# A masked and a plain 4096 x 4096 product on 8 cores: VectorE's program of the masked block pairs in another order

## The chip, the cores and the metric

One Trainium2 chip, one program on its 8 cores. Each core holds 1024 of the 8192 rows of the activations and all weights stream past it. The time is device microseconds of the slowest core. Cores 0 to 3 are one die, 4 to 7 the other.

## The reference, cut to what matters

```python
# data (2, 4096, 4096), weight and W_base (4096, 4096), mask of 0 and 1 in blocks of 32 x 32
block_mask = mask.reshape(128, 32, 128, 32).astype(float32).sum(axis=(1, 3)) > 0
w_masked = weight * repeat(repeat(block_mask, 32, 0), 32, 1)
x = x + einsum('bsk,nk->bsn', layernorm(x), w_masked)          # first product
h = layernorm(x)                                               # second product
combine = renormalised top 2 of softmax(h @ W_router.T)        # 8 experts
x = x + h @ W_base.T + b_base + 2.0 * lora(h, A, B, combine)
```

The layernorm isn't applied ahead of the product: the product of the raw x is corrected with the weight's column sum times the row's negative mean (`nbc`) and scaled by the row's 1/deviation (`rbc`).

## The kernel before, in words

A core works on transposed data: 32 tiles of 128 features by 1024 rows lie in SBUF as `X` (bf16), those of the result of the first product as `X1`. The first product needs 32 weight tiles of 128 x 4096, each of which gives one tile of X1. Tile 2p gives feature tile p, tile 2p+1 feature tile p + 16.

**Masks.** Every weight tile has a mask tile `MK` of 128 x 4096. VectorE folds it in halves, five additions from 2048 columns wide to 128 (`reduce_mask`, L457 to L466); TensorE adds the result over the partitions with a fixed matrix (`block_sums`, L833); VectorE compares that with zero (`compare`, L596) and multiplies the weight tile in place (`multiply`, L602; `mask_weights`, L488 and L491, ahead of the block form). There are two mask slots and four weight slots. POOL issues all loads in one order: two masks, then two weight tiles; a mask load waits until the fold of the tile two before has ended, a weight load until TensorE is done with the tile four before.

**The first 8 tiles** (loop over n, NW = 8) are plain products of 32 steps with three matmuls of 344 columns each (L819). VectorE evicts each (`evict1_psum` L526, `evict1_sum` L531 and L532) and also forms sums of blocks of X (`x_sums(1)` to `x_sums(4)`, the fourth at L644).

**The block form** (pairs p = 4 to 15, two weight tiles each) splits weights and X in 2 x 2 blocks and forms some of the four quarters C11, C22, C12, C21 of the result by a scheme with seven products instead of eight. It needs sums of weight blocks (`masked_sums` L616 to L618, `masked_sum4` L625), for those k from `k_first(p) = max(6, p - 2)` to 15; for the other k, whose blocks of X have been overwritten or were never summed, all eight products are made. So pairs 4 to 8 have the same matmuls, and with each later pair one k more is done in full. TensorE's order in a pair is: product 2 (its first 16 steps), product 1 (waits until VectorE has evicted C21 of the pair before, semaphore `mAf`), the rest of product 2, U2, product 5, `block_sums(2p+2)` (the even one), the rest of C22, the statistics of finished X1 tiles, product U3, the first part of C12, `block_sums(2p+3)` (the odd one), the rest of C12, C21. In the first block pair, p = 4, product 1 comes first. ScalarE copies four of the partial results out of PSUM (L392, L395, L398, L400) and squares X1 tiles for the statistics (L382). All share the buffer `fb`: `m11`, `mu2`, `m12`, `m22`, and `m21` on the same place as `mu2`. `m11`'s last column, `cs1`, holds the column sum of the upper tile, bank 1's last, `cs2`, that of the lower one.

VectorE's order in pair p before: fold mask 2p+2; `masked_sum4`; C11 in `m11` (L675, L677, L648, L649); compare and multiply 2p+2; fold mask 2p+3; C22 in part (L686, L689); compare and multiply 2p+3; `masked_sums(p+1)`; C12 (L696, L698, `x1_part`); and, once TensorE has ended the pair, C21 and C22 (L702, L704, twice `x1_part`). `own` gives an instruction a count of semaphore sDv and waits for it, so that the next instruction of VectorE starts when this one's result is written. The order is written out by hand; no planner is at work.

Behind the 16th pair VectorE forms T1 to T4, the sums of X1 for the second product, and 16 pairs of that follow with the same scheme on all of k.

Of the kernel before, what the change touches and what calls it, by code (L numbers as in the profile page):

```python
# [10 lines left out]
ALU = mybir.AluOpType  # L11
# [8 lines left out]
NWB = 4  # L20
NXC = 16
HT = NT // 2
# [12 lines left out]
def build_core_program():  # L35
# [10 lines left out]
    with ExitStack() as ctx:  # L46
# [167 lines left out]
        mDf = e(nc.semaphore("masked_c22_bank_free"))  # L214
        mAf = e(nc.semaphore("masked_c21_banks_free"))
# [136 lines left out]
        def prog_scalar(a):  # L352
# [33 lines left out]
            for p in range(PW, HT):  # L386
                m = p - PW + 1
                squares(2 * p - 2)
                a.wait_ge(mP1, m)
                if p == PW:  # L390
                    a.wait_ge(sX1, NW)
                a.activation(halves(m11), duo(0, 1), AF.Copy).then_inc(mP1c, 1)  # L392
# [3 lines left out]
                squares(2 * p - 1)  # L396
                a.wait_ge(mP5, m)
                a.activation(m12, bank(4), AF.Copy).then_inc(mP5c, 1)  # L398
                a.wait_ge(mU3, m)
# [48 lines left out]
        def prog_vector(v):  # L448
            dv = 0

            def own(ins):
                nonlocal dv
                ins.then_inc(sDv, 1)
                dv += 1
                v.wait_ge(sDv, dv)

# [150 lines left out]
            def masked_sums(p):  # L607
# [5 lines left out]
                if p > PW:  # L613
                    v.wait_ge(mU2, p - PW)
                    v.wait_ge(mP5, p - PW)
# [31 lines left out]
            def x1_part(ap, n, cols, shape):  # L647
                own(v.tensor_tensor(ap, ap, shape(rbc[:, cols]), op=ALU.mult))  # L648
                return v.tensor_tensor(shape(X1[:, tile_of(n), cols]), ap, shape(X[:, tile_of(n), cols]), op=ALU.add)  # L649

            for n in range(3, NW):
# [4 lines left out]
                if n < 7:  # L656
                    x_sums(n - 2)
            mask_weights(NW + 1)
            evict1_psum(NW - 1)
            masked_sums(PW)  # L660
            evict1_sum(NW - 1)

# [3 lines left out]
            for p in range(PW, HT):  # L666
                m = p - PW + 1
                last = p == HT - 1
                cs1, cs2 = m11[:, 2 * EC - 2:2 * EC - 1], bank(1)[:, EC - 2:EC - 1]
                if not last:  # L670
                    reduce_mask(2 * p + 2)
                masked_sum4(p)
                v.wait_ge(mP2, m)
                v.wait_ge(mP1c, m)
                v.tensor_tensor(halves(m11), halves(m11), duo(*acc_b), op=ALU.add).then_inc(mBf, 1)  # L675
                v.wait_ge(mBf, m)
                own(v.scalar_tensor_tensor(data(m11), halves(nbc[:, H1]), cs1, data(m11), op0=ALU.mult, op1=ALU.add))  # L677
                v.wait_ge(mP5, m)
                x1_part(data(m11), 2 * p, H1, halves)
                if not last:  # L680
                    compare(2 * p + 2)
                    multiply(2 * p + 2)
                    reduce_mask(2 * p + 3)
# [545 lines left out]
```

## Time and profile before

| | |
|---|---|
| median of 3 runs | 954.91 us (953.52 to 955.24) |
| the profiled execution | 957.95 us, span of its slowest core 956.4 us |
| spans of the cores, 0 to 7 | 954.6, 955.2, 956.4, 956.2, 953.9, 951.5, 954.0, 952.6 us |
| granted clock, mean of a core | 0.988 to 0.995 |
| busy: TensorE matmul, VectorE, ScalarE, POOL | 94%, 68%, 15%, 9% of the span |
| chain that ended last | PE 72%, DVE 11%, DMA 7%, issue 5%, another core or an unknown queue 5% |
| the stretches of the first product on core 2 | tiles 0 to 7 until 193.9 us, block pairs until 526.8 us |

The page is of core 2, the slowest. In all rows PE is TensorE, DVE VectorE, ACT ScalarE, POOL GpSimd. A line of a timeline is: start in us from the span's start, duration in us, engine, line of the kernel, operation, what it writes and reads, shape, count, and in brackets the idle time before it with the instruction whose end released it. A matmul's end is modelled: the next one starts before it.

### The profile page before, as it was taken

The page shows a single profiled execution, that of the slowest core. Times are in us where ns is not written, and L with a number is a line of the kernel's source. Part 1 is how long each engine was busy: PE and PEld are TensorE (multiplying, and loading weights), DVE is VectorE, ACT ScalarE, POOL GpSimd, SP SyncE. Part 2 cuts the span into 40 slices and gives each one's busy share as a digit, 9 for nine tenths or more (in the row PEclk, how much of TensorE's full clock was granted, in tenths as well). Part 3 has the DMA queues.
Part 4 walks back from the last instruction along what each step waited for, and adds up shares of the span by engine and source line. Part 5 has one row for each costly group of instructions (what it writes and reads, how often), then busy time and mean ns, then how long its engine had stood idle before and what let it go on. Part 6 is the DMA issues. An engine that isn't in the chain of part 4 may idle for free.

```text
span 956.4 us, 16859 instructions; the slowest of 8 cores (951.5 to 956.4 us)
## 1 busy us (share of the span) xinstructions
PE 895.6 (94%) x6714; PEld 630.0 (66%) x6714; DVE 650.1 (68%) x874; ACT 141.0 (15%) x192; POOL 83.9 (9%) x123
## 2 busy tenths in 40 slices
PE   0659799989999999999999999999999999999997
PEld 0215566667766666677766777777777777777775
DVE  4012688888888888988873898655656566665564
ACT  0643000011101111111011220111111010100110
POOL 5200111001101100011000000000000000000000
PEclk9979999999999999999999999999999999999999
DMA  9999999999999999999955728677787777777741
GB/s 133 166 166 154 170 170 169 164 165 146 151 150 154 150 159 157 159 159 156 148 89 69 104 27 158 127 126 131 135 136 136 133 127 117 128 122 125 129 102 45
DMA packets 42973, 129.31 MB, mean 135 GB/s; under 512 B 2960, under 2 KB 7312, under 8 KB 42896
## 3 DMA queue, kind: packets, MB, share of 16 engines
q0 software_dynamic: 31344, 111.16, 78.9%
q1 hardware_dynamic: 11552, 17.08, 5.2%
q8 instruction: 54, 0.88, 0.4%
q14 instruction: 23, 0.19, 0.1%
HBM read 222.60 MB, written 16.78 MB: 250 GB/s over the span
## 4 chain that ended last, share of the span: by engine, by line
PE 72%; DVE 11%; DMA 7%; issue 5%; another core or an unknown queue 5%; DVEq 0%; POOL 0%; POOLq 0%
PE pbanks L939 21%; PE pbanks L930 14%; PE pbanks L929 14%; PE pbanks L934 8%; PE pbanks L935 8%; PE pbanks L819 7%; DMA W<-w_in 7%; DVE MK L460 2%; DVE fb L648 1%; DVE W L602 1%; DVE MK L461 1%; PE pbanks L839 1%; DVE W L491 1%; DVE MK L462 1%
## 5 line engine op out<-in xcount | busy, mean ns | idle before, releaser
L929 PE MATMUL pbanks<-X,W 128*128 128x258 bf16 x1096 | 245.0, 271 | 4.1 <-DVE fb L704 3.4
L930 PE MATMUL pbanks<-X,W 128*128 128x258 bf16 x1096 | 245.1, 274 | 0.0
L939 PE MATMUL pbanks<-X,W 128*128 128x512 bf16 x748 | 168.9, 379 | 0.0
L819 PE MATMUL pbanks<-X,W 128*128 128x344 bf16 x864 | 137.9, 318 | 23.6 <-DMA X<-xt_in 20.1
L934 PE MATMUL pbanks<-X,W 128*128 128x256 bf16 x648 | 144.6, 273 | 0.0
L935 PE MATMUL pbanks<-X,W 128*128 128x256 bf16 x648 | 144.5, 273 | 0.0
L819 PEld LDWEIGHTS pbanks<-X,W 128*128 128x128 bf16 x864 | 84.5, 100 | 72.7 <-issue 30.6
L939 PEld LDWEIGHTS pbanks<-X,W 128*128 128x128 bf16 x748 | 72.1, 98 | 78.9
L929 PEld LDWEIGHTS pbanks<-X,W 128*128 128x128 bf16 x1096 | 107.4, 98 | 20.2 <-issue 5.4
L930 PEld LDWEIGHTS pbanks<-X,W 128*128 128x128 bf16 x1096 | 104.9, 96 | 16.0
L460 DVE TENSOR_TENSOR MK<-MK 128x2048 bf16<-128x2048 bf16 x32 | 39.0, 1219 | 57.1 <-DMA MK<-mk_in 57.1
L934 PEld LDWEIGHTS pbanks<-X,W 128*128 128x128 bf16 x648 | 63.4, 98 | 17.0 <-issue 5.1
L581 DVE TENSOR_TENSOR MK<-W 128x2048 bf16<-128x2048 bf16 x16 | 19.6, 1225 | 79.0 <-DMA W<-w_in 79.0
L935 PEld LDWEIGHTS pbanks<-X,W 128*128 128x128 bf16 x648 | 63.4, 98 | 11.9
L382 ACT ACTIVATE fb<-X 128x1024 bf16<-128x1024 bf16 x32 | 33.7, 1054 | 247.9 <-DVE X L649 162.3
L939 PE MATMUL pbanks<-X,MK 128*128 128x512 bf16 x256 | 57.8, 379 | 0.0
L930 PE MATMUL pbanks<-X,MK 128*128 128x258 bf16 x256 | 57.7, 274 | 0.0
L929 PE MATMUL pbanks<-X,MK 128*128 128x258 bf16 x256 | 57.7, 271 | 0.0
L350 POOL DMA_DIRECT2D W<-w_in x32 | 22.9, 714 | 384.8 <-PE pbanks L939 294.0
L602 DVE TENSOR_TENSOR W<-W,mb 128x4096 bf16<-128x4096 bf16 x22 | 50.4, 2292 | 3.8 <-DVE mb L596 3.8
L296 POOL DMA_DIRECT2D MK<-mk_in x32 | 23.0, 720 | 323.1 <-DVE ms L466 319.7
L939 PEld LDWEIGHTS pbanks<-X,MK 128*128 128x128 bf16 x256 | 25.0, 98 | 26.9
(183 smaller groups left out, 1013.5 us busy)
## 6 DMA issues: line engine op xcount, KB each, us to landing
W<-w_in POOLq DMA_DIRECT2D x32, 1056.0 KB, 12.4
MK<-mk_in POOLq DMA_DIRECT2D x32, 1024.0 KB, 13.7
W<-w_in POOLq DMA_DIRECT2D x30, 1024.0 KB, 17.6
yt_out<-fb SPq DMA_DIRECT2D x40, 256.0 KB, 9.4
X<-xt_in POOLq DMA_DIRECT2D x16, 512.0 KB, 39.0
yt_out<-XE SPq DMA_DIRECT2D x24, 256.0 KB, 12.3
W<-w_in POOLq DMA_DIRECT2D x8, 256.0 KB, 52.7
W<-a_in POOLq DMA_DIRECT2D x1, 1024.0 KB, 10.6
```

Source lines behind the costliest of these rows:

```text
L296: g.dma_start(MK[:, n % 2, :], mk_in[tile_of(n)], max_dma_last_dim=8192).then_inc(sM[n % 2], 16)
L350: g.dma_start(W[:, i % NWB, :], w2_in[j // 2 + HT * (j % 2)], max_dma_last_dim=8448).then_inc(sW[i % NWB], 16)
L382: a.activation(sq[:, n % 2, :], X1[:, tile_of(n), 0:T], AF.Square).then_inc(sQ1, 1)
L460: own(v.tensor_tensor(m[:, 0:2048], m[:, 0:2048], m[:, 2048:4096], op=ALU.add))
L581: own(v.tensor_tensor(S1, a21, a22, op=ALU.add))
L602: v.tensor_tensor(w4, w4, mb[:, n % 2, :].rearrange("p (k j) -> p k j", j=4).unsqueeze(2) .broadcast_to([128, NT, 32, 4]), op=ALU.mult).th ...
L819: ins = t.matmul(piece(slot, c), lhs(i, kt), src[:, kt, PC * c:PC * (c + 1)], start=start, stop=stop, skip_group_check=True)
L929: t.matmul(bank(acc[0])[:, 0:EC], lw, row[:, 0:EC], start=start, stop=stop, skip_group_check=True)
L930: return t.matmul(bank(acc[1])[:, 0:EC], lw, row[:, TH // 2:TH // 2 + EC], start=start, stop=stop, skip_group_check=True)
L934: t.matmul(bank(acc[0])[:, 0:TH // 2], lw, row[:, 0:TH // 2], start=start, stop=stop, skip_group_check=True)
L935: return t.matmul(bank(acc[1])[:, 0:TH // 2], lw, row[:, TH // 2:TH], start=start, stop=stop, skip_group_check=True)
L939: return t.matmul(bank(acc), lw, row, start=start, stop=stop, skip_group_check=True)
```

## The change

VectorE's program for the block pairs is written anew, with the same operations on the same data. `own`, which waits at once, is replaced by `mark` (gives a count) and `need` (waits for it later), and the instructions of different chains alternate. The last part of pair q (evictions of C21 and C22, the mean term of C12, and the three scalings and additions of C12, C21 and C22) is moved to the head of iteration q + 1, an iteration 16 is added for the last one, and the steps of the fold of mask 2p+2 stand between them. The fold of mask 2p+3 is moved ahead of both multiplies, and compare and multiply 2p+3 directly behind multiply 2p+2. Of `masked_sums(p+1)` the three additions alternate with those of C22. A new semaphore `mQf` tells ScalarE that the column sum in `m11` has been used. C21's banks are free (`mAf`) after the second instruction of the head.

ScalarE squares tile 2p-2 behind the copies of `m11` and `mu2`, and tile 2p-1 behind the copy of `m12`. On TensorE `block_sums(NW + 1)`, that is 9, goes from step 28 of tile 7 to behind product 1 of the first block pair; `block_sums(2p+3)` of the pairs stays. `x_sums(4)` goes from the iteration n = 6 to behind `evict1_sum(7)`, and TensorE's wait for it from U2 to the last product of pair 4.

```diff
@@ -385,17 +386,19 @@
                 squares(n)
             for p in range(PW, HT):
                 m = p - PW + 1
-                squares(2 * p - 2)
                 a.wait_ge(mP1, m)
                 if p == PW:
                     a.wait_ge(sX1, NW)
+                else:
+                    a.wait_ge(mQf, m - 1)
                 a.activation(halves(m11), duo(0, 1), AF.Copy).then_inc(mP1c, 1)
                 a.wait_ge(mU2, m)
                 a.wait_ge(sX1, 2 * p)
                 a.activation(halves(mu2), duo(0, 1), AF.Copy).then_inc(mU2c, 1)
-                squares(2 * p - 1)
+                squares(2 * p - 2)
                 a.wait_ge(mP5, m)
                 a.activation(m12, bank(4), AF.Copy).then_inc(mP5c, 1)
+                squares(2 * p - 1)
                 a.wait_ge(mU3, m)
                 a.activation(halves(m22), duo(0, 1)[:, :, 0:TH // 2], AF.Copy).then_inc(mU3c, 1)
             squares(NT - 2)
@@ -453,6 +456,25 @@
                 ins.then_inc(sDv, 1)
                 dv += 1
                 v.wait_ge(sDv, dv)
+
+            def mark(ins):
+                nonlocal dv
+                ins.then_inc(sDv, 1)
+                dv += 1
+                return dv
+
+            def need(count):
+                v.wait_ge(sDv, count)
+
+            def fold_mask(n, wide):
+                m = MK[:, n % 2, :]
+                if wide == 2048:
+                    v.wait_ge(sM[n % 2], 16 * (n // 2 + 1))
+                if wide == 128:
+                    v.wait_ge(sBd, n - 1)
+                    v.tensor_tensor(ms[:, n % 2, :], m[:, 0:128], m[:, 128:256], op=ALU.add).then_inc(sRed, 1)
+                    return None
+                return mark(v.tensor_tensor(m[:, 0:wide], m[:, 0:wide], m[:, wide:2 * wide], op=ALU.add))
 
             def reduce_mask(n):
                 m = MK[:, n % 2, :]
...
@@ -653,60 +674,109 @@
                 evict1_sum(n - 1)
                 mask_weights(n + 1)
                 reduce_mask(n + 2)
-                if n < 7:
+                if n < 6:
                     x_sums(n - 2)
+            evict1_psum(NW - 1)
             mask_weights(NW + 1)
-            evict1_psum(NW - 1)
             masked_sums(PW)
             evict1_sum(NW - 1)
+            x_sums(4)
 
             def same(ap):
                 return ap
 
-            for p in range(PW, HT):
-                m = p - PW + 1
-                last = p == HT - 1
-                cs1, cs2 = m11[:, 2 * EC - 2:2 * EC - 1], bank(1)[:, EC - 2:EC - 1]
-                if not last:
-                    reduce_mask(2 * p + 2)
+            cs1, cs2 = m11[:, 2 * EC - 2:2 * EC - 1], bank(1)[:, EC - 2:EC - 1]
+
+            for p in range(PW, HT + 1):
+                m, q = p - PW + 1, p - 1
+                tail, body, ahead = p > PW, p < HT, p < HT - 1
+                if tail:
+                    v.wait_ge(mP4, m - 1)
+                    v.scalar_tensor_tensor(m22, nbc[:, H2], cs2, m22, op0=ALU.mult, op1=ALU.add)
+                    v.wait_ge(mCf, m - 1)
+                    v.scalar_tensor_tensor(halves(m21), halves(nbc[:, H1]), cs2, duo(0, 1)[:, :, 0:TH // 2],
+                                           op0=ALU.mult, op1=ALU.add).then_inc(mAf, 1)
+                    v.scalar_tensor_tensor(m12, nbc[:, H2], cs1, m12, op0=ALU.mult, op1=ALU.add).then_inc(mQf, 1)
+                if ahead:
+                    f = fold_mask(2 * p + 2, 2048)
+                if tail:
+                    v.wait_ge(mAf, m - 1)
+                    r21 = times_rbc(m21, H1, same)
+                    r22 = times_rbc(m22, H2, same)
+                    v.wait_ge(mQf, m - 1)
+                    r12 = times_rbc(m12, H2, same)
+                if ahead:
+                    need(f)
+                    f = fold_mask(2 * p + 2, 1024)
+                if tail:
+                    need(r21)
+                    plus_x(m21, 2 * q + 1, H1, same)
+                    need(r12)
+                    plus_x(m12, 2 * q, H2, same).then_inc(sX1, 1)
+                    need(r22)
+                    plus_x(m22, 2 * q + 1, H2, same).then_inc(sX1, 1)
+                if not body:
+                    break
+                if ahead:
+                    need(f)
+                    f = fold_mask(2 * p + 2, 512)
                 masked_sum4(p)
+                if ahead:
+                    need(f)
+                    f = fold_mask(2 * p + 2, 256)
                 v.wait_ge(mP2, m)
                 v.wait_ge(mP1c, m)
                 v.tensor_tensor(halves(m11), halves(m11), duo(*acc_b), op=ALU.add).then_inc(mBf, 1)
+                if ahead:
+                    need(f)
+                    fold_mask(2 * p + 2, 128)
                 v.wait_ge(mBf, m)
-                own(v.scalar_tensor_tensor(data(m11), halves(nbc[:, H1]), cs1, data(m11), op0=ALU.mult, op1=ALU.add))
+                r11 = mark(v.scalar_tensor_tensor(data(m11), halves(nbc[:, H1]), cs1, data(m11),
+                                                  op0=ALU.mult, op1=ALU.add))
+                if ahead:
+                    f = fold_mask(2 * p + 3, 2048)
+                need(r11)
+                r11 = times_rbc(data(m11), H1, halves)
+                if ahead:
+                    need(f)
+                    f = fold_mask(2 * p + 3, 1024)
+                need(r11)
                 v.wait_ge(mP5, m)
-                x1_part(data(m11), 2 * p, H1, halves)
-                if not last:
+                plus_x(data(m11), 2 * p, H1, halves)
+                if ahead:
                     compare(2 * p + 2)
+                    need(f)
+                    f = fold_mask(2 * p + 3, 512)
+                    need(f)
+                    f = fold_mask(2 * p + 3, 256)
+                    need(f)
+                    fold_mask(2 * p + 3, 128)
                     multiply(2 * p + 2)
-                    reduce_mask(2 * p + 3)
+                    compare(2 * p + 3)
+                    multiply(2 * p + 3)
                 v.wait_ge(mU3c, m)
                 v.wait_ge(mD, m)
                 v.tensor_tensor(m22, m22, bank(5), op=ALU.add).then_inc(mDf, 1)
+                if ahead:
+                    lo = 128 * k_first(p + 1)
+                    at = slice(lo - 128 * KM, 128 * (HT - KM))
+                    u, l = W[:, (2 * p + 2) % NWB], W[:, (2 * p + 3) % NWB]
+                    a11, a21, a22 = u[:, lo:2048], l[:, lo:2048], l[:, 2048 + lo:4096]
+                    v.wait_ge(sMk, 2 * p + 2)
+                    v.wait_ge(mU2, m)
+                    v.wait_ge(mP5, m)
+                    f = mark(v.tensor_tensor(mS1[:, at], a21, a22, op=ALU.add))
                 v.wait_ge(mDf, m)
                 v.wait_ge(mP5c, m)
-                own(v.tensor_tensor(m22, m22, m12, op=ALU.add))
-                if not last:
-                    compare(2 * p + 3)
-                    multiply(2 * p + 3)
-                    masked_sums(p + 1)
+                r22 = mark(v.tensor_tensor(m22, m22, m12, op=ALU.add))
+                if ahead:
+                    need(f)
+                    v.tensor_tensor(mS2[:, at], mS1[:, at], a11, op=ALU.subtract)
+                    v.tensor_tensor(a21, a11, a21, op=ALU.subtract).then_inc(sMs, 1)
+                need(r22)
                 v.wait_ge(mP3, m)
                 v.wait_ge(mU2c, m)
                 v.tensor_tensor(halves(m12), data(mu2), halves(bank(4)), op=ALU.add).then_inc(mCf, 1)
-                v.wait_ge(mCf, m)
-                own(v.scalar_tensor_tensor(m12, nbc[:, H2], cs1, m12, op0=ALU.mult, op1=ALU.add))
-                if p < KM + KX:
-                    x1_part(m12, 2 * p, H2, same).then_inc(sX1, 1)
-                v.wait_ge(mP4, m)
-                v.scalar_tensor_tensor(halves(m21), halves(nbc[:, H1]), cs2, duo(0, 1)[:, :, 0:TH // 2],
-                                       op0=ALU.mult, op1=ALU.add)
-                v.scalar_tensor_tensor(m22, nbc[:, H2], cs2, m22, op0=ALU.mult, op1=ALU.add).then_inc(mAf, 1)
-                if p >= KM + KX:
-                    x1_part(m12, 2 * p, H2, same).then_inc(sX1, 1)
-                v.wait_ge(mAf, m)
-                x1_part(m21, 2 * p + 1, H1, same)
-                x1_part(m22, 2 * p + 1, H2, same).then_inc(sX1, 1)
 
             v.wait_ge(sX1, NT)
             v.memset(T2[:, :, TH:RT], 1.0)
@@ -916,8 +986,6 @@
                         block_sums(2)
                     if n >= 2 and kt == (25 if n == 2 else 22 if n < 7 else 8):
                         block_sums(n + 1)
-                    if n == NW - 1 and kt == 28:
-                        block_sums(NW + 1)
                     if n >= 3 and n % 2 == 1 and kt == 20:
                         if n == 3:
                             t.wait_ge(sIni, 2)
...
@@ -959,6 +1027,7 @@
                     product1()
+                    block_sums(NW + 1)
                     t.wait_ge(sEv, NW)
...
                 if p == PW:
-                    t.wait_ge(sTx, 8)
+                    t.wait_ge(sTx, 6)
...
                 t.wait_ge(mU3c, m)
+                if p == PW:
+                    t.wait_ge(sTx, 8)
```

## Rows read from the trace of the kernel before

**Rows 1.** Waits of TensorE, 170 to 530 us: total us, times, longest.

```profile
PE pbanks L929 <- DVE fb L704: 3.4, 4, 0.9
PE pbanks L833 <- DVE ms L466: 2.1, 2, 1.7
```

**Rows 2.** TensorE in order of time: start us, us, instruction, idle before it.

```profile
192.54 0.22 PE L833 MATMUL pbanks<-ms,bdb 128*128 128x128 bf16 x1 [1.70 <-DVE ms L466]
...
193.91 0.27 PE L929 MATMUL pbanks<-X,W 128*128 128x258 bf16 x1
...
197.04 0.27 PE L929 MATMUL pbanks<-X,W 128*128 128x258 bf16 x1 [0.75 <-DVE fb L526]
...
202.70 0.27 PE L929 MATMUL pbanks<-X,SB 128*128 128x258 bf16 x1 [0.62 <-ACT fb L392]
...
207.08 0.22 PE L833 MATMUL pbanks<-ms,bdb 128*128 128x128 bf16 x1
...
216.01 0.22 PE L833 MATMUL pbanks<-ms,bdb 128*128 128x128 bf16 x1
...
226.58 0.27 PE L929 MATMUL pbanks<-X,W 128*128 128x258 bf16 x1 [0.66 <-DVE fb L704]
...
234.50 0.22 PE L833 MATMUL pbanks<-ms,bdb 128*128 128x128 bf16 x1
...
317.50 0.22 PE L833 MATMUL pbanks<-ms,bdb 128*128 128x128 bf16 x1
...
479.50 0.22 PE L833 MATMUL pbanks<-ms,bdb 128*128 128x128 bf16 x1 [0.38 <-DVE ms L466]
```

**Rows 3.** VectorE in order of time, first block pair, same columns.

```profile
201.68 1.22 DVE L460 TENSOR_TENSOR MK<-MK 128x2048 bf16<-128x2048 bf16 x1
203.00 0.69 DVE L461 TENSOR_TENSOR MK<-MK 128x1024 bf16<-128x1024 bf16 x1
...
204.97 0.83 DVE L625 TENSOR_TENSOR W<-W,SB 128x1280 bf16<-128x1280 bf16 x1
205.71 0.68 DVE L675 TENSOR_TENSOR fb<-fb,pbanks 128x516 f32<-128x516 f32 x1
206.50 0.75 DVE L677 SCALAR_TENSOR_TENSOR fb<-nbc,fb 128x512 f32<-128x512 f32 x1
207.42 0.69 DVE L648 TENSOR_TENSOR fb<-fb,rbc 128x512 f32<-128x512 f32 x1 [0.17 <-DVE fb L677]
```

**Rows 4.** VectorE in order of time, before the block form and late in it.

```profile
179.62 2.28 DVE L644 TENSOR_TENSOR X<-X,X 128x4096 bf16<-128x4096 bf16 x1
...
182.42 1.28 DVE L526 SCALAR_TENSOR_TENSOR fb<-nbc,pbanks 128x1032 f32<-128x1032 f32 x1
...
193.40 2.29 DVE L491 TENSOR_TENSOR W<-W,mb 128x4096 bf16<-128x4096 bf16 x1 [0.17 <-DVE mb L488]
...
196.81 0.82 DVE L616 TENSOR_TENSOR SB<-W 128x1280 bf16<-128x1280 bf16 x1
...
199.21 1.22 DVE L531 TENSOR_TENSOR fb<-fb,rbc 128x1024 f32<-128x1024 f32 x1
...
200.53 1.22 DVE L532 TENSOR_TENSOR X<-fb,X 128x1024 bf16<-128x1024 f32 x1
...
470.38 0.75 DVE L702 SCALAR_TENSOR_TENSOR fb<-nbc,pbanks 128x512 f32<-128x512 f32 x1 [2.06 <-PE pbanks L930]
```

**Rows 5.** Waits of TensorE on core 4, 170 to 530 us.

```profile
PE pbanks L929 <- DVE fb L704: 4.3, 4, 1.6
```

**Rows 6.** Windows of core 2: stretch, length, PE busy, granted clock, DMA, GB/s.

```profile
114.00:118.00 4.00, 1.35 (x10) 1.00 1.00 170
118.00:122.00 4.00, 3.91 (x16) 0.57 1.05 174
```

**Rows 7.** The same window of core 0.

```profile
118.00:122.00 4.00, 4.00 (x30) 1.00 1.03 180
```

**Rows 8.** Weight tile loads of L309, 190 to 330 us: issue to landing.

```profile
DMA to landing us min/median/max: 15.7/17.6/21.1
```

More of the change, by code:

```diff
@@ L214, in build_core_program @@
         mDf = e(nc.semaphore("masked_c22_bank_free"))
+        mQf = e(nc.semaphore("masked_column_sums_of_upper_tile_used"))
         mAf = e(nc.semaphore("masked_c21_banks_free"))
@@ L612, in masked_sums @@
                 v.wait_ge(sMk, 2 * p)
-                if p > PW:
-                    v.wait_ge(mU2, p - PW)
-                    v.wait_ge(mP5, p - PW)
                 own(v.tensor_tensor(mS1[:, at], a21, a22, op=ALU.add))
@@ L645, in x_sums, with times_rbc, plus_x @@
                                         op=ALU.subtract).then_inc(sTx, 1)
-            def x1_part(ap, n, cols, shape):
-                own(v.tensor_tensor(ap, ap, shape(rbc[:, cols]), op=ALU.mult))
+            def times_rbc(ap, cols, shape):
+                return mark(v.tensor_tensor(ap, ap, shape(rbc[:, cols]), op=ALU.mult))
+            def plus_x(ap, n, cols, shape):
                 return v.tensor_tensor(shape(X1[:, tile_of(n), cols]), ap, shape(X[:, tile_of(n), cols]), op=ALU.add)
```

## The prediction

> **What bounds the kernel now.** I read first the clock and span of each core (all within 5 us, clock 0.988 to 0.995), then who waits for whom on TensorE while the first product's block form runs, then TensorE and VectorE there instruction by instruction, then the DMA. TensorE is the bound: it is busy for 94% of the span. Between 170 and 530 us it stands still only for VectorE: four times in front of product 1 for the eviction of C21 at L704, 3.4 us together, and twice at a block sum [rows 1]. The places are in [rows 2]: 1.70 us before the block sum at 192.54, 0.75 and 0.62 us in the first block pair (4), then the waits at product 1 of pairs 5 to 8. So the prize is at most some 7 us of 955; from pair 9 on TensorE sets the pace and a shorter VectorE program is worth nearly nothing.
>
> A shown idle is less than the loss. Matmuls last 0.27 us but start every 0.11 (44 of them between 197.04 and 202.70, less the idle, [rows 2]), and idle counts from the modelled end, so each stall costs 0.16 more. Pairs 4 to 8 have the same matmuls; the even block sums of pairs 5 to 8, 234.50 to 317.50, are 27.67 us apart [rows 2]. Without stalls: 8.93 from even to odd (207.08 to 216.01), and from odd to the next even 18.49 less 0.66 less 0.16 = 17.67; together 26.60.
>
> **The change, part by part.**
>
> *Waits of VectorE on itself.* An instruction that needs its predecessor's result starts 0.10 us after its end (L460, 1.22 long, at 201.68; L461 at 203.00), an independent one 0.08 before it (L675, 0.68 long, follows L625, 0.83 long, after 0.74) [rows 3]. A link is thus worth 0.18 us. I count 22 adjacent links in a pair before, 4 after: 18 x 0.18 = 3.2 us less per pair, 27.7 to 24.5. The masks, the finals and the sums themselves are all still there. The Trainium skill ("VectorE: DVE Perf Modes", "The DRAIN you can't avoid") says that chaining without semaphores saves nothing, since the pipe empties after every operation. The rows differ: 0.10 after against 0.08 before. By that rule the weave would save 0 of those 3.2 us.
>
> *Pairs 5 to 8, the gain.* Is TensorE then never held? I put 0 at the last matmul of the pair before. With woven pitches (evictions 0.67, finals 0.61, a whole fold 1.14 + 0.61 + 0.34 + 0.21 + 0.15 = 2.45, each the duration less 0.08), VectorE after the odd block sum's answer needs 0.46 for compare (0.86 from a block sum to its multiply [rows 2, 4], less the answer's 0.4), 2.21 multiply, 3 x 0.61 additions, 3 x 0.74 sums = 6.7 us. TensorE from that block sum to the pair's end takes 17.67 - 3.55 - 7.92 (226.58 to 234.50 [rows 2]) = 6.2 us, and the answer is 0.4 late, so VectorE comes to the new head at 0.9. C21 is evicted as the second instruction, free at 2.5; TensorE asks at 3.55 (32 matmuls). Spare 1.0. The even mask sum is ready at 0.9 + 3 x 0.67 + 6 x 0.61 + 2.45 + 0.74 + 0.61 + 0.3 = 10.7; the block sum comes at 3.55 + 7.92 = 11.5. Spare 0.8. VectorE's loop is even block sum 8.93, + 0.4 + 6.7 + 9.8 = 25.8, under 26.6. VectorE then idles 2 to 3 us ahead of the second compare, whose block sum was not moved. All four stalls go: 3.4 + 4 x 0.16 = **-4.0 us**; what is late next is TensorE itself. If each new wait cost 0.1 unseen (some ten in the loop), the gain would be 3.0.
>
> *Loads.* The mask slots come free 3 to 5 us earlier in a pair. A weight tile lands 15.7 to 21.1 us after issue [rows 8]; its slot frees with the pair's third and fourth products, at 22 and 27; at 17.6 it is there at 39.6 and 44.7, and multiplied at 41.9 and 47.9. Spare 2.3 and 3.2: nothing. At 21.1 it would be 1.2 us late once, into VectorE's idle. The price is 0 to +1. POOL issues in its old order.
>
> *The first pair, the cost.* Two things move. x_sums(4), 2.80 us (179.62 to 182.42 [rows 4]), goes from before the tile 6 eviction to behind the last one. And block_sums(9) goes behind product 1. Now tile 7 ends 1.70 + 0.17 earlier, and product 1 starts at 193.91 - 1.87 = 192.04 instead; its 20 matmuls end at 194.26. There the block sum is; the multiply starts 0.86 behind it (192.54 to 193.40) = 195.12, the masked sums 2.29 + 0.10 later = 197.51, against 196.81 [rows 4]. With x_sums(4) gone VectorE's work ahead of tile 7's end is 2.8 us earlier, so it idles there some 3 us until TensorE has the tile: the time taken out is not used. From the sums on as before: eviction sum at + 2.40, its second half + 1.32, end + 1.22 = 202.45; TensorE's U2 starts 0.95 after that, as 202.70 after 201.75: 203.40, 0.7 later than now. TensorE is done with product 2 at 194.32 + 44 x 0.111 = 199.2 and so stands for 4.2 us. Then VectorE does x_sums(4), 202.38 to 205.18, and only then the first mask fold: 3.29 (201.68 to 204.97 [rows 3]) + 0.74 + 0.61 between its steps - 0.4 for links = 209.4. The even block sum follows at 209.7, against 207.08 now: **+2.6 us**. TensorE, ready at 207.8, waits 1.9 there. Ends: +0.7 if x_sums(4) were hidden after all, +3.2 if all of its time stayed on the path and 0.4 of links too. I take 2.6, each term being a row. The rest of the pair has slack.
>
> *Late pairs.* In pair 14 the even block sum is set by VectorE: 479.50 - 470.38 = 9.12 us after it took up the last eviction, with 0.38 idle [rows 2, 4]. New: 3 x 0.67 + 6 x 0.61 + 2.45 + 0.34 + 0.61 + 0.33 = 9.40, as m12's mean term (L698), earlier done before the pair ended, now stands behind it. +0.3 there, +0.3 in pair 13, some 0.3 regained in pairs 10 and 11: **+0.3** (0 to +0.9). *End of the product:* 3 x 0.67 + 6 x 0.61 = 5.67 against 2 x 0.67 + 3 x 1.40 = 5.54: **+0.1**. ScalarE's squares go behind the copies; the second pair of them ends at 13.5, wanted at 14.2: 0.
>
> **Sum.** -4.0 + 2.6 + 0.3 + 0.1 = -1.0 us on the profiled execution's 957.95 (span 956.4). The three timed runs have median 954.91: 953.9.
>
> **The rivals.**
>
> *A, more comes back.* Core 4 lost 4.3 us at L704, once 1.6 [rows 5]: a late weight delayed its eviction, and the new order has 1 us more room for it. If the slowest core of a run is such a one, -0.9 more; and if x_sums(4) costs 1.5 less than I say, 951.9 to 953.0, say 952.4. Against: the slowest core (2) shows only 3.4.
>
> *B, slower: the clock falls in the first pair.* On core 2, after 2.7 us without a matmul, the granted clock was 0.57 in 118 to 122 us, 1.2 GHz for most of it; core 0, with less idle in one piece, kept 1.00 [rows 6, 7]. The 4.2 us gap before U2 is longer than either. 16 matmuls instead of 30 in 4 us is about 1.8 us lost. That much hides in the 1.9 us stall at the even block sum. Decisive is whether the low clock lasts past 209.7: each further 4 us costs 1.8; two of them give -1.0 + 3.6 = +2.6, 957.5. The Trainium skill ("TensorE: Matmul & The Clock Gate", Part 1) has the clock gated by recent activity, and halved after idling; the trace agrees, with 0.57. By that rule one dip is near certain, but busy work behind it ends it.
>
> *C, VectorE stays the bound* in pairs 5 to 8: woven waits cost 0.1 or more, or the wait for the unmoved second block sum closes the loop. The 0.8 spare must go first; each 0.2 above costs 0.8 over four pairs. At 0.5 above: -4.0 + 2.0: 955.9. Were the links worth nothing, the loop is 25.8 + about 2 = 27.8: no gain at all, 958. Against it: the 0.18 us is plain in the rows.
>
> **Chances.** Forecast 0.53, A 0.24, B 0.10, C 0.13. A measurement of this kernel tells 0.2%, 1.9 us. Faster (under 953.0): most of A, and 0.08 of the forecast: 0.28. Slower (above 956.8): B, 0.02 of C: 0.12. Same: 0.60. Range 951.6 to 957.0; the forecast's own is 952.6 to 955.3.
>
> **What would show it.** Even block sums of pairs 5 to 8 26.6 us apart (27.67: C). No wait for the C21 eviction at product 1. Idle of some 4 us before the first pair's U2 and 1.9 before its even block sum at 209.7; if the latter stands at 207, the cost term is wrong. VectorE idle 2 to 3 us before each second compare. Idle of 0.6 in pair 14. Granted clock near 205 us below 1 for a short while; below 1 at 212 is B. Wrong altogether if a wait of VectorE for a weight or mask appears in the block pairs.

## The result: 0.14% faster, and the profile after

Over 22 runs each the changed kernel has median 952.9 us, the one before 954.17. In some executions of either kernel the cores of one or both dies ran at a lower granted clock (1002 to 1054 us); the ratio of the others is 0.9986, 95% interval 0.9980 to 0.9992. That is 1.3 us less (0.8 to 1.9); 1.0 us less was forecast. The profiled execution took 952.84 us, the span of its slowest core, core 2 again, is 951.0.

The two profiled executions do not compare by their spans: 3.3 of the 5.4 us between them had arisen before anything that was changed, in the wait for the first loads (the block sum of tile 8 stands at 177.96 us now, 181.23 before). So I measure all block sums from that of tile 8, which neither program delays.

| us behind the block sum of tile 8, core 2 | before | changed |
|---|---|---|
| even block sum, pair 4 | 25.85 | 28.40 |
| even block sum, pair 5 | 53.27 | 55.01 |
| even block sum, pair 8 | 136.27 | 134.83 |
| even block sum, pair 12 | 243.23 | 240.80 |
| even block sum, pair 14 | 298.27 | 296.26 |

The chain that ended last, from the changed kernel's page (shares of the span by engine); VectorE had 11% of it before:

```profile
PE 85%; DMA 6%; another core or an unknown queue 4%; DVE 2%; issue 1%; POOL 0%; ACT 0%; DVEq 0%; POOLq 0%; ACTq 0%
```

Who waited for whom on TensorE of the changed kernel, 170 to 530 us (total, times, longest):

```profile
PE pbanks L997 <- ACT fb L394: 4.1, 1, 4.1
PE pbanks L903 <- DVE ms L475: 0.6, 1, 0.6
PE pbanks L903 <- issue: 0.2, 1, 0.2
```

The four waits for the C21 eviction of [rows 1] are gone; instead there is one wait of 4.1 us for a copy of ScalarE (0.62 us before, [rows 2]). TensorE in order of time (start, duration, instruction, idle before it), the even block sums of pairs 4, 5, 8, 13 and 14 and the odd one of pair 4 (215.29), to be laid beside [rows 2]:

```profile
200.11 0.27 PE L997 MATMUL pbanks<-X,SB 128*128 128x258 bf16 x1 [4.06 <-ACT fb L394]
...
206.36 0.22 PE L903 MATMUL pbanks<-ms,bdb 128*128 128x128 bf16 x1
...
215.29 0.22 PE L903 MATMUL pbanks<-ms,bdb 128*128 128x128 bf16 x1
...
232.97 0.22 PE L903 MATMUL pbanks<-ms,bdb 128*128 128x128 bf16 x1
...
312.79 0.22 PE L903 MATMUL pbanks<-ms,bdb 128*128 128x128 bf16 x1
...
446.18 0.22 PE L903 MATMUL pbanks<-ms,bdb 128*128 128x128 bf16 x1 [0.18 <-issue]
...
474.22 0.22 PE L903 MATMUL pbanks<-ms,bdb 128*128 128x128 bf16 x1 [0.56 <-DVE ms L475]
```

From 232.97 to 312.79 it is three pairs, 26.61 us each, against 27.67 before, with no wait of TensorE shown between them: TensorE's own pace. VectorE of the changed kernel, same columns:

```profile
189.07 1.29 DVE L548 SCALAR_TENSOR_TENSOR fb<-nbc,pbanks 128x1032 f32<-128x1032 f32 x1 [2.81 <-PE pbanks L889]
...
191.35 0.29 DVE L510 TENSOR_SCALAR mb<-pbanks 128x128 bf16<-128x128 f32 x1 [0.98 <-PE pbanks L903]
...
194.21 0.82 DVE L635 TENSOR_TENSOR SB<-W 128x1280 bf16<-128x1280 bf16 x1
...
199.08 2.29 DVE L663 TENSOR_TENSOR X<-X,X 128x4096 bf16<-128x4096 bf16 x1
...
215.69 0.29 DVE L618 TENSOR_SCALAR mb<-pbanks 128x128 bf16<-128x128 f32 x1 [2.35 <-PE pbanks L903]
...
242.30 0.29 DVE L618 TENSOR_SCALAR mb<-pbanks 128x128 bf16<-128x128 f32 x1 [3.26 <-PE pbanks L903]
```

Here the reader sees VectorE idle 2.81 us until tile 7 is there (L548), then 0.98 us until the moved block sum of tile 9 (L510), the masked sums start at 194.21, and `x_sums(4)` (L663 at 199.08) stands between the last eviction and the first fold. The last two lines are the second compare of pairs 4 and 5, for which VectorE waits 2.35 and 3.26 us.

The granted clock of core 2 in windows of 2 us (length, PE busy, clock, DMA share, GB/s):

```profile
198.00:200.00 2.00, 0.00 (x0) 1.00 1.04 168
200.00:202.00 2.00, 1.89 (x11) 0.60 1.07 180
202.00:204.00 2.00, 2.00 (x12) 0.54 1.03 152
204.00:206.00 2.00, 2.00 (x12) 1.00 1.04 193
```

and of core 7, whose U2 began at 196.4:

```profile
196.00:198.00 2.00, 1.57 (x8) 0.50 1.08 170
198.00:200.00 2.00, 2.00 (x11) 0.50 1.01 166
200.00:202.00 2.00, 2.00 (x9) 0.50 1.07 182
202.00:204.00 2.00, 2.00 (x11) 0.94 1.05 168
```

After 4.1 us without a matmul the clock was at half (1.2 GHz) on all eight cores, here for two windows, there for three. None of them shows that in this stretch of the kernel before.

### The profile page after: what moved, and what is told of

It is laid out like the page before. It is cut to its first block, busy times and chain, and to the rows that moved or that the text cites. A ratio compares the mean times of both kernels' runs of the same rounds, so it can differ in the third digit from the quotient of the medians.

```text
span 951.0 us, 16871 instructions; the slowest of 8 cores (947.1 to 951.0 us)
## 1 busy us (share of the span) xinstructions
PE 894.2 (94%) x6714; PEld 630.6 (66%) x6714; DVE 632.9 (67%) x874; ACT 139.5 (15%) x192; POOL 84.0 (9%) x123
## 4 chain that ended last, share of the span: by engine, by line
PE 85%; DMA 6%; another core or an unknown queue 4%; DVE 2%; issue 1%; POOL 0%; ACT 0%; DVEq 0%; POOLq 0%; ACTq 0%
PE pbanks L1007 25%; PE pbanks L998 16%; PE pbanks L997 16%; PE pbanks L889 9%; PE pbanks L1002 9%; PE pbanks L1003 9%; DMA W<-w_in 6%; PE pbanks L909 1%; DVE W L513 1%; PE pbanks L903 0%; POOL MK L297 0%; DVE X L670 0%; DVE X L554 0%; DVE MK L482 0%
## 5 line engine op out<-in xcount | busy, mean ns | idle before, releaser
L477 DVE TENSOR_TENSOR MK<-MK 128x2048 bf16<-128x2048 bf16 (+1 forms) x88 | 57.4, 652 | 1.4
L482 DVE TENSOR_TENSOR MK<-MK 128x2048 bf16<-128x2048 bf16 x10 | 12.2, 1222 | 55.1 <-DMA MK<-mk_in 55.0
```

The costliest lines, as they stand in the source:

```text
L477: return mark(v.tensor_tensor(m[:, 0:wide], m[:, 0:wide], m[:, wide:2 * wide], op=ALU.add))
```

## The experiments

Ratios are to the kernel before, run beside each on the same chip. Not all ran on one chip (the kernel before had 954.4 us beside the first four, 957.8 beside the next four, 956.0 beside the last two), so only ratios compare. The table is of the slowest core of each profiled run, in us behind the block sum of tile 8.

| run | even, pair 4 | even, pair 5 | even, pair 8 | even, pair 14 | ratio, 95% interval |
|---|---|---|---|---|---|
| before | 25.85 | 53.27 | 136.27 | 298.27 | 1 |
| changed | 28.40 | 55.01 | 134.83 | 296.26 | 0.9986 (0.9980 to 0.9992) |
| pairs only | 25.86 | 52.61 | 132.49 | 293.93 | 0.9960 (0.9948 to 0.9973) |
| entry only | 28.18 | 56.76 | 139.78 | 301.70 | 1.0039 (1.0027 to 1.0052) |
| x_sums(4) back | 29.31 | 55.92 | 135.74 | 297.16 | 0.9994 (0.9985 to 1.0003) |
| x_sums(4) back, gap filled | 26.53 | 53.13 | 132.95 | 294.38 | 0.9963 (0.9951 to 0.9976) |
| changed, gap filled | 28.40 | 55.00 | 134.82 | 296.25 | 0.9974 (0.9963 to 0.9985) |
| waits at once | 29.20 | 57.40 | 142.23 | 316.51 | 1.0208 (1.0192 to 1.0223) |
| mask 9 early, x_sums(4) in the pair | 24.51 | 57.79 | 137.60 | 299.19 | 1.0004 (0.9994 to 1.0013) |
| the same and late fold | 24.00 | 58.26 | 138.08 | 298.34 | 0.9985 (0.9974 to 0.9996) |
| pairs only and late fold | 25.86 | 52.46 | 132.28 | 292.54 | 0.9946 (0.9935 to 0.9958) |
| mask 9 early and late fold | 26.67 | 53.27 | 133.09 | 293.35 | 0.9942 (0.9927 to 0.9956) |

**The two halves of the change, each alone.** The new pair program with the old entry:

```diff
-                if n < 6:
+                if n < 7:
                     x_sums(n - 2)
-            evict1_psum(NW - 1)
             mask_weights(NW + 1)
+            evict1_psum(NW - 1)
             masked_sums(PW)
             evict1_sum(NW - 1)
-            x_sums(4)
...
+                    if n == NW - 1 and kt == 28:
+                        block_sums(NW + 1)
...
                     product1()
-                    block_sums(NW + 1)
```

> The change without its entry: x_sums(4) again before the tile 6 eviction, block_sums(9) again at step 28 of tile 7, the multiply of tile 9 ahead of the tile 7 eviction; the pair program as changed. My sum: the four stalls at product 1 go (-4.0), pairs 9 to 14 as the changed kernel shows (-0.6), entry cost 2.6 not paid: some 4.6 us under the kernel before, 3.3 under the changed one, the first even block sum (pair 4) where it was before relative to tile 7. Rival (the entry is needed by the new pair program, because its head or folds come too late without it): stalls in pair 4 and no more than 1 us under the changed kernel.

Measured: 0.9960, 3.8 us under the kernel before, 3.8 us by the trace at pair 8 and 4.3 at pair 14. The new pair program keeps its gain without the new entry. VectorE does wait here on every core, 2.6 to 4.5 us, for the mask of tile 11 in pair 4; it costs TensorE 0.4 us at most (pair 5 at 52.46 to 52.82 on the eight cores).

The other half is the reverse of these lines in the kernel before, and with them TensorE's wait for `x_sums(4)` where the change has it:

> The kernel before with only the entry moved (x_sums(4) behind the last eviction, block_sums(9) behind product 1), the pair program as before. My sum: +2.6 us from a 4.2 us gap before U2 of pair 4 and 1.9 us at its even block sum, minus what the pairs 5 to 8 absorb: nothing, as VectorE sets their pace and is 2.6 later: 2.6 us slower than before. Rival (a clock dip outlasts the stall): 4 us or more slower, clock below 1 after the first even block sum. Rival (the delay is absorbed): same as before.

Measured: 1.0039, 3.7 us slower; by the trace 2.3 at pair 4 and 3.5 at pair 8. The expectation was too low because it took "2.6 later" for both engines. VectorE comes out of the entry later than TensorE does, and with the old pair program, which has no room, product 1 of pair 5 waits 1.59 us for C21 instead of 0.66 [rows 2]; another 0.23 is lost before the odd block sum of pair 4 (9.16 behind the even one instead of 8.93):

```profile
227.19 0.27 PE L928 MATMUL pbanks<-X,W 128*128 128x258 bf16 x1 [1.59 <-DVE fb L705]
```

So the halves alone are a loss of 3.7 us and a gain of 3.8, and together 1.3 less: behind the new pair program the entry costs 2.5 us (0.9986 against 0.9960), as that program, having room, doesn't pass on VectorE's lateness, only TensorE's.

**What holds the even block sum of pair 4: instructions or the clock?** In the changed kernel it stands where the prediction put it, but without the 1.9 us of idle before it that the prediction had there: U2 began at 200.11 and TensorE was busy until 206.36. Four kernels separate the two causes: `x_sums(4)` in its old place or the new one, the gap before U2 empty or filled with 18 matmuls of no use.

```diff
+                if p == PW:
+                    for _ in range(18):
+                        t.matmul(bank(4), bdb[:], X[:, 0, 0:512], start=True, stop=True, skip_group_check=True)
                 t.wait_ge(sMs, m)
```

> The changed kernel with x_sums(4) back ahead of the tile 6 eviction, where VectorE is idle for 2.8 us; block_sums(9) stays behind product 1. If only instructions counted, the even block sum of pair 4 comes 1.9 us earlier and the kernel is 1.9 us under the changed one. If the clock dip that follows the 4.1 us gap is what fills the time until that block sum (as its trace suggests: U2 and product 5 took 6.25 us instead of 4.4, with no idle), TensorE gets there no earlier and the gain is 0 to 0.5 us, clock near 200 to 204 us at half.

> The same with 18 matmuls of 512 columns into the free bank 4 between product 2 and U2 of pair 4, 3.9 us of work of no use in the gap of 4.1 us (the result is unchanged, as product 5 starts that bank anew). Clock theory: no dip, U2 and product 5 take 4.4 us, even block sum of pair 4 some 1.8 us earlier than in the changed kernel, total 1.5 to 1.9 us under it. Instruction theory: the same as the run without the filling.

> The changed kernel with the 18 matmuls in the gap before U2 of pair 4 (the result is unchanged). If VectorE's mask fold behind x_sums(4) sets the even block sum, it stays 28.4 us behind that of tile 8 on all cores, though the clock does not fall; cores on which the low clock lasted 6.8 us come down from 28.8 to 29.3 to 28.4: total 0 to 0.9 us under the changed kernel. If the dip was what cost, it falls by 1.5 us or more.

| even block sum of pair 4, us behind that of tile 8, by core | gap empty | gap filled |
|---|---|---|
| x_sums(4) behind the last eviction | 28.40 on six cores, 28.82 and 29.33 | 28.40 on all eight |
| x_sums(4) in its old place | 28.17 on five cores, 29.20 to 29.35 on three | 26.52 to 26.56 on all eight |

The clock of the slowest core (core 5) with `x_sums(4)` back and the gap empty:

```profile
200.00:202.00 2.00, 2.00 (x11) 0.50 1.08 182
202.00:204.00 2.00, 2.00 (x11) 0.50 1.07 156
204.00:206.00 2.00, 2.00 (x8) 0.66 0.99 172
```

and with the gap filled (core 3):

```profile
198.00:200.00 2.00, 1.86 (x9) 1.00 1.08 176
200.00:202.00 2.00, 1.97 (x18) 1.00 1.00 156
202.00:204.00 2.00, 2.00 (x13) 1.00 1.05 193
```

Taking 2.8 us of work out of VectorE's way gives 0.2 us while the gap is empty and 1.9 when it is filled. Two causes stand side by side and end within 0.25 us of each other: the clock at half (U2 and product 5 take 6.0 us instead of 4.4, ready at 28.2) and VectorE's fold (ready at 28.4). Removing one shows only the other. With the gap filled and `x_sums(4)` behind the eviction, the forecast's idle appears, 1.72 before the even block sum:

```profile
209.04 0.22 PE L903 MATMUL pbanks<-ms,bdb 128*128 128x128 bf16 x1 [1.72 <-DVE ms L475]
```

By time too: 0.9994 to 0.9963 by filling with `x_sums(4)` back, 3 us; 0.9986 to 0.9974 with it behind, 1.1 us, whose intervals overlap. Moving `x_sums(4)` back alone gained nothing (0.9994 against 0.9986, intervals overlapping). The rest of the 3 us, against the 1.6 at most cores, is probably in the cores on which the low clock lasted longer (2.7 to 2.8 us there), as the slowest core sets the time; only one execution of each was traced.

**What one wait costs.** The changed kernel with each marked instruction waited for at once:

```diff
             def mark(ins):
                 nonlocal dv
                 ins.then_inc(sDv, 1)
                 dv += 1
+                v.wait_ge(sDv, dv)
                 return dv
```

> The changed kernel in its new order, but each marked instruction of VectorE is waited for at once, so 13 more links in a pair. My row theory (0.18 us a link): the chain from the odd block sum to the next even mask sum is 1.6 us longer, with 0.9 us spare: even block sums of pairs 5 to 8 27.3 us apart instead of 26.6, waits at the block sums of all pairs, longest in pair 14 (1.5 to 2), some 5 to 7 us slower than the changed kernel, slower than the one before. If a wait on one's own predecessor costs nothing, as the Trainium skill's page VectorE: DVE Perf Modes has it of a semaphore behind each operation: the same time as the changed kernel.

Measured: 1.0208, 20 us slower than the kernel before and 21 slower than the changed one; the even block sums of pairs 5 to 8 are 28.3 apart. The direction is that of the rows, the size is not: I said 27.3 and 5 to 7 us. TensorE's waits at block sums, and VectorE in one pair:

```profile
PE pbanks L904 <- DVE ms L476: 17.5, 11, 2.5
```

```profile
285.02 1.22 DVE L478 TENSOR_TENSOR MK<-MK 128x2048 bf16<-128x2048 bf16 x1
...
286.42 1.49 DVE L668 TENSOR_TENSOR fb<-fb,rbc 128x512 f32<-128x512 f32 x2 [0.17 <-DVE MK L478]
...
288.08 0.69 DVE L668 TENSOR_TENSOR fb<-fb,rbc 128x512 f32<-128x512 f32 x1 [0.17 <-DVE fb L668]
...
288.94 0.69 DVE L478 TENSOR_TENSOR MK<-MK 128x1024 bf16<-128x1024 bf16 x1 [0.17 <-DVE fb L668]
...
291.62 0.41 DVE L478 TENSOR_TENSOR MK<-MK 128x512 bf16<-128x512 bf16 x1
292.28 0.82 DVE L645 TENSOR_TENSOR W<-W,SB 128x1280 bf16<-128x1280 bf16 x1 [0.24 <-DVE MK L478]
```

The added wait stands in front of the waits that were there already, and their number decides the gap. With one wait between two instructions it is 0.10 us from end to start, as in [rows 3]: the first two of the L668, shown together, last 1.49, nearly twice 0.69 with 0.10 between. With two it is 0.17: the added one and that for `mAf` or `need` (L478 to L668, L668 to L478). With three it is 0.24: the added one, `mA12` and `sMs` (L478 to L645). So a link is worth 0.18 us, as the rows say, and each further wait behind it some 0.07. The kernel before has the same: 0.17 before L648 (waits for sDv and mP5) [rows 3], and also before L466 (sDv and sBd). The edit put nine links between the odd block sum and the next even mask sum, 9 x 0.18 = 1.6 us as I expected, and 11 waits stand behind them, 11 x 0.07 = 0.8; the trace has 2.5 more (from the second compare to the start of the even mask sum 18.4 instead of 15.9 us). The prediction's loop of 25.8 plus 2.5 is 28.3. And it hits the even block sums of all eleven pairs: pairs 5 to 8 are 1.7 us longer each, pairs 9 to 14 2.1 against the changed kernel (174.3 us for the six against 161.4), and the late ones I had counted too low. By the rule of the Trainium skill that the prediction weighed ("VectorE: DVE Perf Modes", "The DRAIN you can't avoid"), this kernel would have had the time of the changed one; the measurement decides against it here.

**A better entry?** The multiply of tile 9 goes into VectorE's 2.8 idle us, `x_sums(4)` into pair 4 where VectorE waited 2.35:

```diff
+            mask_weights(NW + 1)
             evict1_psum(NW - 1)
-            mask_weights(NW + 1)
             masked_sums(PW)
             evict1_sum(NW - 1)
-            x_sums(4)
...
                     multiply(2 * p + 2)
+                    if p == PW:
+                        x_sums(4)
                     compare(2 * p + 3)
```

with `block_sums(9)` back at step 28 of tile 7.

> The changed kernel with a third entry: block_sums(9) at step 28 of tile 7 and the multiply of tile 9 ahead of the tile 7 eviction, into the 2.8 us in which VectorE idled, and x_sums(4) in pair 4 between the first multiply and the second compare, where VectorE idled 2.35 us. By the rows of the changed kernel: multiply 9 done at 190.3, eviction 191.6, masked sums 194.1, U2 at 197.5 instead of 200.1, no gap over 0.8 us and so no clock dip; masks folded at 199.8, before TensorE asks at 201.9: even block sum of pair 4 4.5 us earlier than in the changed kernel, 2.0 earlier than with the entry of before. Total 948.4 to 949, ratio 0.994. Rival (the x_sums(4) in the pair delays the second compare or the last product): a stall of 1 to 2 us in pair 4 and a total of 950 or more.

Measured: 1.0004, no gain at all. The even block sum of pair 4 is 4 us earlier than in the changed kernel, and then VectorE waits 6.11 us for the mask of tile 11, comes late to `x_sums(4)` (L663), and TensorE waits 1.52 and 3.42 us. VectorE, TensorE, and the landing of that mask, issued at 189.40:

```profile
204.17 0.75 DVE L733 SCALAR_TENSOR_TENSOR fb<-nbc,fb 128x512 f32<-128x512 f32 x1 [0.32 <-issue]
...
211.04 1.23 DVE L477 TENSOR_TENSOR MK<-MK 128x2048 bf16<-128x2048 bf16 x1 [6.11 <-DMA MK<-mk_in]
...
217.56 2.28 DVE L663 TENSOR_TENSOR X<-X,X 128x4096 bf16<-128x4096 bf16 x1
```

```profile
215.65 0.22 PE L904 MATMUL pbanks<-ms,bdb 128*128 128x128 bf16 x1 [1.52 <-DVE ms L475]
...
220.59 0.37 PE L1005 MATMUL pbanks<-X,W 128*128 128x256 bf16 x1 [3.42 <-DVE XE L663]
```

```profile
DMA to landing us min/median/max: 21.5/21.5/21.5
```

21.5 us from issue to landing, against a median of 12.0 over all mask loads on the changed kernel's page. In the changed kernel this mask is issued as early (8.9 us behind the block sum of tile 8 in both) and takes 18.0 to 20.5 on the eight cores; there VectorE comes later and hardly waits. So the idle time I wanted to fill was in part that of this load. And the clock falls again behind the gap of 3.42 us, on all eight cores of this run; core 1:

```profile
220.00:222.00 2.00, 1.41 (x7) 0.53 1.05 156
222.00:224.00 2.00, 2.00 (x14) 0.62 1.03 147
```

In the next run it stayed at 1.00 on cores 0 and 1, and there pair 5 stands at 54.9 and 53.5, against 55.4 to 58.3 on the six others. The mask, the place of `x_sums(4)` and the clock act together; what each of them cost wasn't separated.

The late pairs, on top of it:

```diff
+                if ahead and p >= 12:
+                    f = fold_mask(2 * p + 2, 2048)
                 if tail:
                     v.wait_ge(mP4, m - 1)
...
-                if ahead:
+                if ahead and p < 12:
                     f = fold_mask(2 * p + 2, 2048)
```

> The same, and in pairs 12 to 14 the first step of the even mask's fold (1.14 us) stands ahead of the wait for the pair's end, where VectorE waits for TensorE anyway. The stalls before the even block sums of pairs 13 and 14 (0.18 and 0.56 shown, odd to even 17.59 and 17.97 instead of 17.24) go: 1.1 us less by the trace, 0.8 to 1.1 of time, which the interval may not tell from the kernel without it. Rival (those stalls are not the fold's): odd to even stays at 17.6 and 18.0.

Measured: from the odd to the next even block sum 17.25 us in pairs 13 and 14, as expected, from 17.59 and 17.97; 0.9985 against 1.0004, 1.8 us, of which the trace shows 1.1; the intervals just overlap.

**Versions that beat both kernels.**

> The new pair program with the entry of the kernel before, and in pairs 12 to 14 the first fold step ahead of the wait for the pair's end. Entry and weave as in the run of the pairs only (ratio 0.9960), the stalls of pairs 13 and 14 gone as in the run with the late fold (1.1 us): ratio 0.995, some 4.9 us under the kernel before. Rival (the gains do not add, the second product's weights or the clock take it back): 0.996 or more.

Measured: 0.9946, 5.2 us under the kernel before, as expected; against the pairs only (0.9960) the intervals overlap. The waits of TensorE that are left, 170 to 530 us, are those of the old entry:

```profile
PE pbanks L904 <- DVE ms L488: 1.7, 1, 1.7
PE pbanks L1000 <- DVE fb L548: 0.8, 1, 0.8
PE pbanks L1000 <- ACT fb L394: 0.6, 1, 0.6
```

> The same with the third entry, but x_sums(4) behind the last eviction instead of inside pair 4: mask 9 multiplied in VectorE's idle time, U2 of pair 4 at 19.6 behind the block sum of tile 8, x_sums(4) 2.8 us, even block sum at 25 instead of 25.86: 0.9 us under the run before it if the loads keep up. Rival (the mask of tile 11, landed 21.5 us after its issue in the run with x_sums(4) in the pair, sets pair 4): VectorE waits 1 to 4 us for it, the odd block sum 9 to 10.5 behind the even, no gain or a loss of up to 1 us against the run with the old entry.

Measured: 0.9942, the same within the intervals, so the expected 0.9 us did not come. U2 started between 19.62 and 20.97 on the eight cores, as the weights of tile 9 landed now in time, now late. The even block sum of pair 4 stood at 25.87 to 27.19 and not at 25: 6.2 us behind U2 as in the changed kernel, because `x_sums(4)` and the fold behind it set it here too. VectorE's wait for mask 11, 1.4 to 3.1 us on the eight cores, fell into its idle time, and the odd block sum stood 8.93 behind the even. So the rival had the wait and the missing gain right, but not their link: the mask did not set pair 4.

## Why the prediction was right, and where not, by its steps

- **Gain in pairs 5 to 8, -4.0.** Shown: 27.67 to 26.61 three times, and pair 4 to pair 5 27.42 to 26.61: 2.55 - (134.83 - 136.27) = 4.0 us. The pair program alone gave 3.8 us at pair 8. VectorE waits 2.35 and 3.26 before the second compare, forecast 2 to 3. Its own saving is larger than the 3.2 us of the prediction: a pair is 27.7 us of its work before and 26.6 less the wait of 3.3 now, so 4.3 less. The traces have 23 links in a pair before and 2 after, not 22 and 4, and eight of the 23 have more than one wait. It changed nothing in the sum, as TensorE sets the pace once the links are gone.
- **Cost of the entry, +2.6.** The even block sum is 2.55 later; U2 22.15 behind tile 8's block sum against 21.47. Size and place are right, but the step "TensorE, ready at 207.8, waits 1.9" failed: TensorE was not ready, it ran at half clock. VectorE's fold, which the term was built on, did set the place on six cores, as filling the gap showed (28.40 with and without); that the low clock added nothing there is the luck of two causes ending within 0.25 us of each other. Of rival B (the clock falls) the fall was right on all eight cores, and so was what it hides behind; it outlasted the stall on two cores, by 0.4 and 0.9 us, not by the 3.6 that would have made the kernel slower. The trace agrees with the Trainium skill ("TensorE: Matmul & The Clock Gate", Part 1), which has the clock halved after idling: behind the gap the lowest window of 2 us has 0.50 to 0.54 granted on every core.
- **Late pairs, +0.3.** The term was mis-sized: pairs 9 to 14 gave 0.6 us instead (-2.01 at pair 14 against -1.44 at pair 8). Pairs 13 and 14 lost 0.2 each between odd and even, near the forecast 0.3. But pairs 9 to 12 gained 1.0, where I had 0.3. About 0.3 of it is the fold being in time in pairs 10 and 11; the other 0.7 lies between even and odd block sums (9.15, 9.36, 9.57 against 9.38, 9.68, 9.73 in pairs 9 to 11), without any idle shown. The trace of the kernel before has where 0.5 of it went, in pairs 9 and 10 (TensorE from 350.45 and from 377.42 us on, VectorE's last fold step):

```profile
350.23 2.75 PE L939 MATMUL pbanks<-X,W 128*128 128x512 bf16 x12
352.54 0.23 DVE L466 TENSOR_TENSOR ms<-MK 128x128 bf16<-128x128 bf16 x1 [0.17 <-DVE MK L463]
353.05 0.22 PE L833 MATMUL pbanks<-ms,bdb 128*128 128x128 bf16 x1
...
377.18 2.75 PE L939 MATMUL pbanks<-X,W 128*128 128x512 bf16 x12
379.54 0.23 DVE L466 TENSOR_TENSOR ms<-MK 128x128 bf16<-128x128 bf16 x1 [0.17 <-DVE MK L463]
380.02 0.22 PE L833 MATMUL pbanks<-ms,bdb 128*128 128x128 bf16 x1
```

  These matmuls start every 0.216 us (13 of them take 2.81 us up to the odd block sum in the changed kernel), so the twelve leave room for the odd block sum at 352.82 and 379.77. It comes 0.23 and 0.25 later, and 0.28 and 0.25 behind the end of the last step of its mask's fold: it waited for VectorE, and nearly all of that stall lies under the modelled end of the matmul ahead, so it does not show as idle. The changed order folds that mask earlier, and the stall is gone. The prediction had left the odd block sums of these pairs out. The last 0.2 stand directly behind the even block sums of pairs 10 and 11; their cause is open.
- **Tail, +0.1; loads, 0.** From the even block sum of pair 14 to the end of the span 476.8 against 476.9. The page's core waits for no weight or mask in the block pairs, but cores 0, 4 and 6 do, once each in pair 4, 0.45 to 0.56 us for the mask of tile 11; core 0:

```profile
203.64 1.23 DVE L477 TENSOR_TENSOR MK<-MK 128x2048 bf16<-128x2048 bf16 x1 [0.45 <-DMA MK<-mk_in]
```

  That is the sign the prediction called "wrong altogether", and its working on loads had only weights in it, not this mask. The price of 0 held all the same: the odd block sum of pair 4 stands 8.93 or 8.94 behind the even one on these cores too.
- **A link, 0.18 us.** Right for one wait; it left out the 0.07 of each further wait at the same place, which its own [rows 3] hold (0.17 before L648). The worry that a woven wait costs 0.1 unseen did not come true: in the changed kernel instructions whose waits were met long before start 0.08 before the end of the one ahead.
- **From trace to time.** -2.0 at pair 14 of core 2 became -1.3 in the median. The cores with the longer low clock are the likely part of it, as filling the gap brings 0.9974; it isn't shown to be all. Of rival A the mechanism came: cores 1 and 4, which had lost more to a late weight before (pair 5 at 54.03 and 54.25), are 2.7 us earlier at pair 14, core 2 is 2.0. They are not the slowest cores, so the time doesn't show it. So the nearness of 1.0 to 1.3 is in part luck: the late pairs gave 0.9 more than forecast, and 0.7 was lost between trace and time.
- **What TensorE waits for.** "Only for VectorE" in the first paragraph of the prediction overlooks the 0.62 us for ScalarE's copy in its own [rows 2]; no term of the sum rests on it.

## What to carry to other kernels

Judge a reordering by the engine that sets the pace, stretch by stretch: the pair program was worth 3.8 us where VectorE held TensorE, and the entry cost 2.5 behind it and 3.7 without it, as it put work where VectorE had no idle time and made TensorE stand for 4.1 us. Count the waits at a link too, not only the links. Undo each half alone before believing a small sum. Where a stall is expected on TensorE, ask what the clock does in it: a stall and a slow stretch behind it can hide each other, and then taking away either one alone gives nothing.

## What the runs showed of the hardware that I had not expected

After 4.1 us without a matmul the clock was at half on all eight cores, in all four kernels with that gap. Shorter gaps went either way. In the kernel before, near 115 us, cores 2 and 3 fell after 2.73 and 3.06 us, and the six others, with no gap over 2.39 us, did not; of the eight cores of the run with the late fold on top, core 0 kept 1.00 behind a gap of 3.4 us, core 1 behind one of 2.7, and five fell behind 3.4 and one behind 3.2. How long it then stayed differed between cores of one run (two or three 2 us windows). 18 matmuls without use in the gap kept the clock at 2.4 GHz on all eight cores and were worth up to 3 us. VectorE started 0.10 us after the end of its predecessor with one wait between them, 0.17 with two and 0.24 with three.
